# A selective-scan layer on eight cores: operand rows loaded by half unit, decay rows stacked in a tile of their own, and the slot tables of all engines rewritten

**Trace summary.** One profiled execution on the slowest core, in us unless ns is written; L12 is line 12 of the kernel. 1 busy time (PEld: TensorE's weight loads), 2 busy tenths in 40 slices (PEclk: granted clock), 3 DMA queues, 4 the chain that ended last, 5 costly groups with the idle time before them and its releaser, 6 DMA issues. The chain is left out here.

```text
span 1007.9 us, 15494 instructions; the slowest of 8 cores (986.3 to 1007.9 us)
## 1 busy us (share of the span) xinstructions
PE 807.7 (80%) x5042; PEld 359.4 (36%) x5042; DVE 751.0 (75%) x1325; ACT 515.9 (51%) x849; POOL 372.7 (37%) x490
## 2 busy tenths in 40 slices
PE   1515878397995999699995999598996999688998
PEld 1402312043442433344442433334343433323356
DVE  4125699497995989598895879689695999499961
ACT  1413565174762667265662577265563676254631
POOL 5221164135542364235442355236332364133310
PEclk9657667597997989897797889899697999889999
DMA  5171022500343012501242011601233012600000
GB/s 146 53 115 23 1 72 41 64 2 6 83 60 43 1 50 54 73 12 27 58 61 43 2 44 49 85 11 27 53 57 41 12 48 52 75 11 1 1 12 11
DMA packets 54659, 42.32 MB, mean 42 GB/s; under 512 B 24401, under 2 KB 50098, under 8 KB 52786
## 3 DMA queue, kind: packets, MB, share of 16 engines
q1 hardware_dynamic: 52194, 36.60, 20.8%
q10 hardware_dynamic: 1872, 4.20, 1.3%
q0 software_dynamic: 512, 0.53, 0.3%
HBM read 21.85 MB, written 19.40 MB: 41 GB/s over the span
## 5 line engine op out<-in xcount | busy, mean ns | idle before, releaser
L850 ACT ACTIVATE AR<-DT,ACOL 128x512 f32<-128x512 f32 x510 | 322.4, 686 | 386.7 <-PE DT L1325 384.5
L1080 DVE TENSOR_TENSOR HR<-V,U 128x512 f32<-128x512 f32 x512 | 327.0, 678 | 183.2 <-PE U L1336 163.5
L624 POOL TENSOR_TENSOR V<-AR,HR 128x256 f32<-128x256 f32 x255 | 193.1, 757 | 493.4 <-DVE HR L1080 410.9
L1072 DVE TENSOR_TENSOR V<-AR,HR 128x256 f32<-128x256 f32 x510 | 332.7, 691 | 0.0
L1325 PE MATMUL DT<-RM,SEL 128*128 128x512 bf16 x510 | 175.1, 422 | 79.5 <-issue 74.5
L1336 PE MATMUL U<-RM,LS 24*128 24x256 bf16 x1024 | 147.3, 293 | 68.8 <-DVE HR L1080 44.6
L1352 PE MATMUL Y<-HR,CS 128*32 128x256 f32 x2048 | 181.6, 430 | 0.9 <-DVE HR L1080 0.9
L1336 PEld LDWEIGHTS U<-RM,LS 24*128 24x128 bf16 x1024 | 41.1, 94 | 216.8 <-DVE HR L1080 127.6
L1325 PEld LDWEIGHTS DT<-RM,SEL 128*128 128x128 bf16 x510 | 41.8, 101 | 168.5 <-issue 118.7
L1296 PE MATMUL BA<-W,HH 128*128 128x256 f32 x240 | 65.6, 409 | 0.0
L1352 PEld LDWEIGHTS Y<-HR,CS 128*32 128x32 f32 x2048 | 42.0, 113 | 63.1 <-issue 61.7
(11 more groups left out here) (151 smaller groups left out, 796.2 us busy)
## 6 DMA issues: line engine op xcount, KB each, us to landing
RM<-rows_x SPq DMA_DIRECT2D x64, 192.0 KB
LS<-rows_b SPq DMA_DIRECT2D x64, 72.0 KB
rows_x<-HI SPq DMA_DIRECT2D x16, 192.0 KB, 2.3
rows_x<-MID SPq DMA_DIRECT2D x16, 192.0 KB, 2.3
rows_x<-LO SPq DMA_DIRECT2D x16, 192.0 KB, 2.3
W<-in_w ACTq DMA_DIRECT2D x2, 1024.0 KB, 9.5
rows_b<-HI SPq DMA_DIRECT2D x16, 96.0 KB, 2.1
rows_b<-MID SPq DMA_DIRECT2D x16, 96.0 KB, 2.2
```

What stands on the lines that cost most here:

```text
L624: tt(V[:, 0, cols], AR[:, t % A_RING, 0, cols], HR[:, (t - 1) % H_RING, 0, cols], ALU.mult).then_inc(v_pool_done, 1)
L850: f(AR[:, t % A_RING, e], DT[e][:, :], ACT.Exp, scale=ACOL[:, 0:1]).then_inc(a_ready, 1)
L1072: tt(V[:, e, cols], AR[:, t % A_RING, e, cols], HR[:, (t - 1) % H_RING, e, cols], ALU.mult).then_inc(v_done, 1)
L1080: tt(HR[:, t % H_RING, e], V[:, e], U[e][:, :], ALU.add).then_inc(h_done, 1)
```

**Old kernel.**

| what | before |
|---|---|
| median of 3 runs | 1012.71 us |
| span of the profiled execution (core 1, the slowest; the others 986.3 to 997 us) | 1007.9 us |
| busy: TensorE / VectorE / ScalarE / GpSimd | 807.7 / 751.0 / 515.9 / 372.7 us |
| mean granted TensorE clock, core 1 | 0.853 |
| state update L1080 (HR<-V,U), 512 of them | 327.0 us busy, 183.2 us idle ahead of them |
| decay products L1325 (DT<-RM,SEL), 510 of them | 175.1 us busy, 79.5 us idle ahead of them |
| ScalarE's table loads, 48 in all | 1.283 us each |
| RM<-rows_x / LS<-rows_b, 64 transfers each | 192 KB / 72 KB each, 8 of each per unit |
| first state update / last state update end | 86.8 us / 976 us |

**Reference program.**

```python
h = layernorm(emb_table[x] @ proj_w.T)
x_main, z = split(layernorm(h, ln_g, ln_b) @ W_in.T)
xc = silu(conv1d_causal(x_main, 4 taps) + conv_b)
dt = softplus(xc @ W_dt.T + b_dt);  Bm = xc @ W_B.T;  Cm = xc @ W_C.T
A  = -exp(A_log)                               # N values
for t in range(256):                           # one sequence; state s is D x N
    s   = exp(A * dt[t][:, None]) * s + xc[t][:, None] * Bm[t][None, :]
    y[t] = s @ Cm[t] + xc[t] * Dp
h1 = h + layernorm(h) + (y * silu(z)) @ W_out.T
# feed-forward on layernorm(h1); m1, m2 are outer products of tokens 1 to 16 of the same sequence
hid = gelu(hn @ W1.T + scale * (hn @ m1.T) + b1)
out = h1 + hid @ W2.T + scale * (hid @ m2.T) + b2
```

**Change tried.**

- RM and LS hold one unit instead of two, and 9 rows of x and B per sequence instead of 9 and 3 of dt. SyncE loads half 0 of the next unit (`rows0`) and, at the beginning of the next unit, half 1 (`rows1`); each has its own semaphore.
- The rows of dt go into DTR, 6 rows for each of 16 steps (96 rows), by 6 transfers per half (`decay0`, `decay1`) that follow `rows0`. SEL picks the step. DTR still holds two units.
- TensorE issues U one step ahead of the step whose slots follow, both halves interleaved, and DT three steps ahead, before the slots and not behind them. ScalarE's exponentials stand two steps ahead.
- All slot tables are new; some steps are cut finer or put together. Exp and Ln use one table set, loaded by hand. SZ and XD hold three units instead of four.
- The matrices of the token-made weights (O1, E1, SM) and the bias row (BDT1, ONES) are 128 rows high, filled with zeros, instead of 32 rows and 1 row.

```diff
-KEPT = 4
+KEPT, GATES = 4, 3
...
-NROWB = NPROD + PARTS
-NROW = NB * NROWB
+NROW = NB * NPROD
+NROWX = NPROD + PARTS
...
-A_RING, H_RING = 4, 4
+H_RING = 4
+A_RING, U_RING = 4, 2
+AHEAD = 2
...
-PE_LATE = {"xm0": 0, "xm1": 1, "z0": 4, "z1": 4, "dt0": 7, "dt1": 8, "bc": 9, "xt": 11}
...
-ACT_LATE = {"xnT": 0, "xm": 3, "cv0": 5, "silu": 8, "dtx": 10, "na": 10, "e": 11, "bc": 12, "xt": 12, "hi_xb": 15,
-            "ln": 16, "mid_xb": 17, "hi_dt": 20, "mid_dt": 21}
...
-POOL_LATE = {"w": 13, "xd0": 13, "xd1": 13, "r1_xb0": 14, "r1_xb1": 14, "cl0": 16, "cl1": 16, "lo_xb0": 17,
-             "lo_xb1": 17, "r1_dt0": 20, "r1_dt1": 20, "lo_dt0": 23, "lo_dt1": 25}
...
+PE_LATE = {"xm0": 0, "xm1": 1, "z0": 5, "z1": 6, "dt0": 7, "dt1": 8, "bt": 8, "bc": 10, "xt": 10}
...
+ACT_LATE = {"xnT": 0, "xm": 2, "cv0": 4, "silu": 7, "dtx": 8, "na": 9, "e": 11, "bc": 11, "xt": 11, "hi_xb": 12,
+            "ln": 13, "mid_xb": 17, "hi_dt": 17, "mid_dt": 22}
...
+POOL_LATE = {"w": 14, "xd0": 14, "xd1": 14, "r1_xb0": 14, "r1_xb1": 17, "cl0": 17, "cl1": 17, "lo_xb0": 18,
+             "lo_xb1": 18, "r1_dt": 21, "lo_dt": 25}
...
+SP_LATE = {"hi": 23, "mid": 26, "lo": 27, "hi_dt": 27, "mid_dt": 28, "lo_dt": 28, "rows0": 28, "decay0": 28,
+           "decay1": 29}
+SP_NEXT = {"rows1": 8}
...
-        SZ = sb("SZ", [128, KEPT, T2, D])
-        XD = sb("XD", [128, KEPT, T2, D])
-        RM = sb("RM", [128, 2, PH, Q, D], BF16)
-        LS = sb("LS", [128, 2, PH, Q, NB * N], BF16)
+        SZ = sb("SZ", [128, GATES, T2, D])
+        XD = sb("XD", [128, GATES, T2, D])
+
...
         CT = sb("CT", [128, 2, T2, S, Q])
...
+            parts = {"hi": (0, HI, "act", "hi_xb"), "mid": (1, MID, "act", "mid_xb"), "lo": (2, LO, "pool", "lo_xb")}
+
+            def write_part(name):
+
+                i, part, e, step = parts[name]
+
+                def write(n, first=False):
+                    par = n % 2
+                    late(sp, None, n, first).after(e, step)
                     for h in range(T2):
                         sp.dma_start(xs[par, PARTS * i:PARTS * (i + 1), h].rearrange("r p d -> p r d"),
                                      part[:, h * D:(h + 1) * D].unsqueeze(1).broadcast_to([128, PARTS, D])
...
-                for i, (part, e, step) in enumerate(parts_dt):
-                    c.after(e, step)
+                return write
+
+            def write_decay(i, part, e, step):
+
+                def write(n, first=False):
+                    par = n % 2
+                    late(sp, None, n, first).after(e, step)
                     for h in range(T2):
                         sp.dma_start(xs[par, NPROD + i, h],
                                      part[:, XB + h * D:XB + (h + 1) * D]).then_inc(rows_written[par][h], 16)
-                for h in range(T2):
+                return write
+
+            def load_decay(h):
+
+                def load(n, first=False):
+                    par = n % 2
                     sp.wait_ge(rows_written[par][h], written_count(n))
+                    if first:
+                        sp.wait_ge(zeroed_dve, 1)
+                    elif n > 1:
+
+                        sp.wait_ge(dt_ready, HALVES * (n - 1) * TU)
+                    for i in range(PARTS):
+                        x = xs[par, NPROD + i, h].rearrange("(g b q) d -> b q g d", b=NB, q=Q)
+                        for b in range(NB):
+                            row = PARTS * b + i
+                            sp.dma_start(DTR[row:row + NB * PARTS * (Q - 1) + 1:NB * PARTS, par, h],
+                                         x[b]).then_inc(decay_rows[par][h], 16)
+                return load
+
+            def load_rows(h):
+
+                def load(n, first=False):
+                    par = n % 2
+                    sp.wait_ge(rows_written[par][h], written_count(n))
+                    if not first:
+
+                        sp.wait_ge(u_ready, HALVES * ((n - 1) * TU + (h + 1) * Q))
                     for e in range(HALVES):
                         for b in range(NB):
-                            row = row_tile(h, e) + NROWB * b
-                            for dst, src, rows in ((RM, xs, NROWB), (LS, bs, NPROD)):
-                                x = src[par, :, h].rearrange("r (g b q) d -> b r g (q d)", b=NB, q=Q)[b]
-                                sp.dma_start(dst[row:row + rows, par].rearrange("r g q d -> r g (q d)"),
-                                             x[:, PH * e:PH * (e + 1)]).then_inc(rl_loaded[par][h], 16)
+                            row = row_tile(h, e) + NPROD * b
+                            for dst, src in ((RM, xs), (LS, bs)):
+                                x = src[par, 0:NPROD, h].rearrange("r (g b q) d -> b r g (q d)", b=NB, q=Q)[b]
+                                sp.dma_start(dst[row:row + NPROD].rearrange("r g q d -> r g (q d)"),
+                                             x[:, PH * e:PH * (e + 1)]).then_inc(rl_loaded[h], 16)
+                return load
 
             def lora_rows():
 
                 sp.wait_ge(lora_perm, 1)
...
 
-            spread_operands(0, 0, first=True)
-            for n in range(1, UNITS):
-                if n == 2:
-                    lora_rows()
-                spread_operands(n, n % 2)
+            steps = {name: write_part(name) for name in parts} | {
+                "hi_dt": write_decay(0, HI, "act", "hi_dt"),
+                "mid_dt": write_decay(1, MID, "act", "mid_dt"), "lo_dt": write_decay(2, LO, "pool", "lo_dt"),
+                "rows0": load_rows(0)} | {f"decay{h}": load_decay(h) for h in range(T2)}
+            LATE = by_slot(SP_LATE, steps)
+            NEXT = by_slot(SP_NEXT, {"rows1": load_rows(1)})
+            for name in SP_LATE:
+                steps[name](0, first=True)
+            load_rows(1)(0, first=True)
+            for m in range(UNITS):
+                for t in range(TU):
+                    if m:
+                        for step in NEXT.get(t, []):
+                            step(m)
+                    if m + 1 < UNITS:
+                        for step in LATE.get(t, []):
...
         @block.scalar
         def _(act):
-            f = nc.scalar.activation
+            def f(dst, src, func, **kw):
+                table = {ACT.Exp: "natural_log_exp_and_others", ACT.Ln: "natural_log_exp_and_others",
+                         ACT.Silu: "silu_and_others", ACT.Gelu: "gelu_and_others"}.get(func, loaded[0])
+                if table != loaded[0]:
+                    nc.scalar.preload_act_table_set(table)
+                    loaded[0] = table
+                return nc.scalar.activation(dst, src, func, **kw)
...
 
-            def scan_step(m, t):
-                T = m * TU + t
-                if T == 0:
-
-                    nc.scalar.sem_inc(a_ready, HALVES)
+            def scan_step(T):
+
+                if T >= SEQ:
                     return
                 for e in range(HALVES):
                     act.wait_ge(dt_ready, HALVES * T + e + 1)
-                    act.wait_ge(v_done, HALVES * T + e + 1)
-                    if e == 0:
-                        act.wait_ge(v_pool_done, T + 1)
-                    f(AR[:, t % A_RING, e], DT[e][:, :], ACT.Exp, scale=ACOL[:, 0:1]).then_inc(a_ready, 1)
+                    if T > A_RING:
+                        act.wait_ge(v_done, HALVES * (T - A_RING) + e + 1)
...
-
-                n, local = divmod(T, TU)
-                par = n % 2
+            def scan_u(T):
+
+                if T >= SEQ:
+                    return
+                m, t = divmod(T, TU)
+                if t % Q == 0:
+                    pe.wait_ge(rl_loaded[t // Q], rl_count(m))
+                pe.wait_ge(h_done, HALVES * (T + 1))
+                for g in range(PH):
+                    for e in range(HALVES):
+                        row = row_tile(t // Q, e)
+                        rows = slice(row, row + NROW)
+                        last = mm(u_bank(T, e)[:, g * D:(g + 1) * D], LS[rows, g, t % Q, :], RM[rows, g, t % Q, :],
+                                  start=True, stop=True, tile_position=(row, 0))
+                        if g == PH - 1:
+                            last.then_inc(u_ready, 1)
+
+            def scan_dt(T, e):
+
+                if T >= SEQ:
+                    return
+                n, t = divmod(T, TU)
+                h, q = divmod(t, Q)
                 if T == 0:
-                    nc.tensor.sem_inc(dt_ready, HALVES)
+                    nc.tensor.sem_inc(dt_ready, 1)
                     return
-                if local == 0:
-                    for h in range(T2):
-                        pe.wait_ge(rl_loaded[par][h], rl_count(n))
-                for e in range(HALVES):
-                    pe.wait_ge(a_ready, HALVES * T + e + 1)
-                    mm(DT[e][:, :], SEL[:, HALVES * (local // Q) + e, :], RM[:, par, :, local % Q, :],
-                       start=True, stop=True).then_inc(dt_ready, 1)
-
-            def scan_u(m, t):
-
```

(158 more changed lines are left out.)

67 lines of the change are left out of this document (28 added, 39 removed).

**Forecast.** Inside a unit VectorE and TensorE were taken as near their limit, with the hand-over between units left unfilled. Sum: 1012.7 - 73 (boundaries) - 12 (start) - 10 (slots, table loads) = about 918 us, range 890 to 955 us.

**Effect.** The edit saved 10.0% of the run time.

The kernel after takes 909.55 us (median of 4 runs, 905.26 to 923.54) beside 1013.43 us (4 runs) for the kernel before: ratio 0.8996, 95% interval 0.8931 to 0.9061. The profiled execution has a span of 903.4 us where the one before had 1007.9. Comparisons leave out runs in which one die's cores showed a lower granted clock than the other's, as in the run of 923.54 us.

A forecast was written before the change was run, and what follows sets the result against it.

The forecast's parts named there:

- The seven hand-overs: At the seven unit boundaries, where the first DT waits for both halves' rows: 73 us off.
- The start: At the kernel's start, where the first unit waits 21.7 us more: 12 us off.
- The load's time: Loads ahead of a unit's first DT: only rows0 and decay0, some 14 us at the old pace instead of 27.
- the wait should vanish: VectorE's wait at a unit boundary, 10.69 us: gone, as VectorE stopped only 17 to 18 us after the loads began.
- The failed step: Remaining waits for U (67 us) and GpSimd (18.6 us): new slots and fewer table loads may give back some 10 us.
- The zero rows cost nothing on this path.: Zero-filled rows of the bias and token-made weight matrices: no cost on this path, put at nothing in the sum.

**Why the prediction was right, and which of its terms was not.**

The prediction was 918 us, 890 to 955; measured 909.55 us, ratio 0.8996.

- **Main cause.** At the end of each unit TensorE stood before the first DT of the next (the product that spreads dt over the rows) until the rows of both halves had landed, 27 us after the first load, and VectorE stood behind it: the last of a unit's 32 steps, step 31, took 14.1 us in the median and 2.4 us after. This hand-over and the same wait at the start hold 93.9 of the 104.5 us of the two traces (80.6 + 13.3). With this alone put into the kernel before, each half in a row tile of its own and DT waiting for its half, the kernel took 910.8 us (ratio 0.9047 beside 0.8996 for the whole change). With the rows of half 0 loaded twice in the kernel after, it took 1013.4 us (one run).
- **The seven hand-overs, forecast 73 us: measured 80.6 us.** The forecast went by TensorE's idle time, 74.5 us. VectorE stood still longer: 81.5 us ahead of these seven steps before, 1.2 us after. A part of the difference is that TensorE came out of its idle stretch at half clock (granted clock 1.00 from 405 to 420 us, 0.50 from 423 to 430 us; the first two DT took 1.01 us before, 0.60 after).
- **The start, forecast 12 us: measured 13.3 us.**
- **The load's time, forecast some 14 us: measured 16.7 us.** The term was scaled by bytes, for half 0's rows and its decay rows. By the trace half 0's rows alone took 14.7 us to land where their bytes give 11; the decay rows were 1.9 us behind them. The six transfers of half 1's decay rows were issued by 362.7 us too, while half 0's rows were still landing (until 365.94 us). With them it is 1.25 MB, and at the old pace some 16 us; that they cost the difference is argued, no run leaves them out. The prediction said the wait should vanish because 17 to 18 us were to be had; it nearly did, with nothing to spare: two of seven boundaries still waited, 1.0 us at most.
- **The failed step: 10 us from new slots and fewer table loads.** About that much did come off outside the hand-over (7.4 us in the other steps, 3.1 us at the end), but that the sum fits is luck. The other steps of the eight units took 789.5 us before and 782.1 us after; the kernel before with half loading alone, with none of the other parts, has 782.3 us for them. The 3.1 us at the end are about what the padding gives there: a pair of LoRA's products holds TensorE 0.41 us with 32 rows and 0.22 us with 128, at the same clock, and the end has 16 such pairs. The table loads by hand look like a loss: with automatic loads the kernel after took 898.6 us.
- **"The zero rows cost nothing on this path."** They were put at nothing without a reason. They cost nothing, and more was missed: with bias and LoRA at their old heights of 1 and 32 rows, beside the new tables, the kernel took 931.6 us, and the mean clock fell from 0.90 to 0.88. Of the 25.3 us between the two spans 11.8 us lie behind the last state update, where TensorE ran at clock 0.50 from 893 to 908 us though the profile shows no gap on it.
- **What stays open.** The parts beside the half loading add up to about nothing (909.6 against 910.8 us; 5 us by the mean of the eight cores, 895.8 against 900.6), though full height was worth 22 us, DT ahead of the slots 13 to 17 us (two runs), and the hand-placed loads cost about 11 us, each measured by taking one part out of the kernel after. So something in the rest, the slot tables perhaps, costs some 25 us, or the parts' worths aren't additive. In one place they aren't: the end behind the last update takes 40.3 us with low heights beside the new tables, and 31.5 us with the same heights beside the old ones. No run takes the slot tables alone.

**What to carry to other kernels.**

When a loop is cut into units, look at the step at the unit's boundary by itself: a wait of 10 us that the total shows as an average was worth more than all retuning of the steps within. Ask which bytes the first consumer needs, put only these ahead of it in the queue, and look whether an operand that spans more rows than it needs ties it to the rest. After a wait is taken away, read the granted clock before judging the time, and take the parts of a large change out one by one: one of them may cost time.

**What was not expected of the hardware.**

- With DT over 64 rows in place of 128, and half 1 loaded together with half 0, the granted clock of all eight cores was 0.77 to 0.84 in all six runs, and the kernel took 989.9 us; with 128 rows and half 1 loaded later it was 0.89 to 0.92, and 910.8 us. The kernel before beside the first showed 0.85 to 0.88. The DT products have the same columns in both. The Trainium skill, "TensorE: Matmul & The Clock Gate", Part 1, says that the default state is throttled and activity releases it; the two levels named there, 1.2 and 2.4 GHz, are those of the 64-row run's rows (0.50 and 1.00). But in three windows of 3 us of it, between 469 and 484 us, the profile shows TensorE busy for 3.00 us each, and it stayed at the lower level. Which of the run's two differences counts was not separated.
- Padding bias and LoRA with zeros to 128 rows took 22 us off the kernel (931.6 to 909.6 us), with a higher mean clock (0.90 where it was 0.88), though the products have more rows to read. At the same clock of 1.00 a pair of LoRA's products held TensorE 0.41 us until the next one with 32 rows, 0.22 us with 128.
- The Trainium skill, "ScalarE: Activation LUTs", in its rules for kernel authors, advises the set that holds both Exp and Ln, one load in place of two. The loads did fall, from 48 to 32, at 1.283 us each in the trace, but the time did not: the kernel was about 11 us slower than with 48 automatic loads (5 us by the mean of the eight cores). At the kernel's end a load written by hand stood behind the semaphore wait of its activation and was paid after it, and an automatic one was done within the wait; this place is worth about 1 us, and the rest is not located.
